# A two-layer graph kernel: weighted sums on GpSimd, zero products and split activations between its loops

## What was changed

- GpSimd makes the weighted sums of chunks 1 to 5, once the inverse weights are there; VectorE keeps chunk 0. VectorE's scale and shift of the chunk before now come after its addition to X.
- TensorE's spin ahead of the first turn goes from 32 to 44 products, the one after the first products from 16 to 12, and two more follow the products of each later group but the last two.
- ScalarE copies one turned group in the middle of each chunk of activations (1 to 4); the first turned group is copied there too, and no longer ahead of chunk 1.

```diff
-    SPIN = 32
+    SPIN = 44
...
+        def weighted_sums(b0, b1):
+
+            return (T1[:, b0:b1, :].rearrange("p b (h d) -> p b h d", h=HEADS),
+                    sums[:, b0:b1, 0:D].rearrange("p b (h d) -> p b h d", h=HEADS),
+                    sums[:, b0:b1, D:MSG].rearrange("p b (h a) -> p b h a", a=1).to_broadcast([P, b1 - b0, HEADS, DH]))
...
             rows_to_float()
+            pool.wait_ge(s_inverse, 1)
+            for b0, b1 in NORMS[1:]:
+                nc.gpsimd.tensor_tensor(*weighted_sums(b0, b1), ALU.mult).then_inc(s_weighted, 1)
...
             act.wait_ge(s_list1, 16)
+            root_of1(0)
+            act.wait_ge(s_scale1, 1)
+            activate1(*NORMS[0]).then_inc(s_act[1], 1)
             kept_t = kept_u = 0
-            root_of1(0)
-            activate1(0)
-            keep_turned4(0)
-            kept_t = 1
-            for n, (b0, b1) in enumerate(NORMS):
-                if n + 1 < len(NORMS):
-                    root_of1(n + 1)
-                if n + 2 < len(NORMS):
-                    activate1(n + 1)
-                while kept_t < len(TURN4) and TURN4[kept_t][1] <= b1:
+            for n in range(1, len(NORMS) + 1):
+                turned_by = NORMS[n - 1][1]
+                if n < len(NORMS):
+                    root_of1(n)
+                if n < len(NORMS) - 1:
+                    b0, b1 = NORMS[n]
+                    act.wait_ge(s_scale1, n + 1)
+                    activate1(b0, (b0 + b1) // 2)
+                    if kept_t < len(TURN4) and TURN4[kept_t][1] <= turned_by:
+                        keep_turned4(kept_t)
+                        kept_t += 1
+                    activate1((b0 + b1) // 2, b1).then_inc(s_act[1], 1)
+                while kept_t < len(TURN4) and TURN4[kept_t][1] <= turned_by:
...
-            spin(SPIN // 2)
+            spin(12)
             turn4(1)
             for t in range(1, len(TURN4)):
                 if t + 1 < len(TURN4):
                     turn4(t + 1)
                 products4(t)
+                if t + 2 < len(TURN4):
+                    spin(2)
...
-            v.link(nc.vector.reciprocal(weights, weights))
+            nc.vector.reciprocal(weights, weights).then_inc(s_inverse, 1)
...
-                v.link(nc.vector.tensor_tensor(X[:, cut, :], X[:, cut, :], T1[:, cut, :], ALU.add))
+                if n:
+                    dve.wait_ge(s_weighted, n)
+                nc.vector.tensor_tensor(X[:, cut, :], X[:, cut, :], T1[:, cut, :], ALU.add).then_inc(s_xw, 1)
+                if n:
+                    scale_and_shift(n - 1)
+                dve.wait_ge(s_xw, n + 1)
...
+            dve.wait_ge(s_inverse, 1)
+            v.link(nc.vector.tensor_tensor(*weighted_sums(*NORMS[0]), ALU.mult))
             dve.wait_ge(s_dinv, 1)
             for n in range(len(NORMS)):
-                weighted(n)
-                if n >= 1:
-                    scale_and_shift(n - 1)
                 statistics(n)
...
+            dve.wait_ge(s_weighted, len(NORMS) - 1)
             nc.vector.memset(sums[:, :, :], 0.0).then_inc(s_add[1], 1)
```

More of the change, by code:

```diff
@@ L298, in gnn_kernel @@
         s_scale1 = sem("scale_of_activations1")
+        s_inverse = sem("inverse_weight_sums")
+        s_xw = sem("weighted_sums_added")
+        s_weighted = sem("weighted_sums_made")
         s_t4 = sem("activations1_turned")
@@ L740, in root_of1, with activate1 @@
                 nc.scalar.activation(rstd[:, cut], var[:, cut], ACT.Sqrt, bias=eps[:, 0:1]).then_inc(s_root[1], 1)
-            def activate1(n):
-                act.wait_ge(s_scale1, n + 1)
-                for b in range(*NORMS[n]):
+            def activate1(b0, b1):
+                for b in range(b0, b1):
                     ins = nc.scalar.activation(H[:, b, :], X[:, b, :], ACT.Relu, scale=scale_n[:, b:b + 1],
                                                bias=shift_n[:, b:b + 1])
-                ins.then_inc(s_act[1], 1)
+                return ins
             def keep_turned4(t):
```

## The computation

```python
h = maximum(layernorm(x), 0)
q, k, v = (h[src] @ qW), (h[dst] @ kW), (h[dst] @ vW)          # 4 heads of 24
e = exp(clip(sum(q * k), -10, 10))                             # per edge and head
x = x + h + segment_sum(e / (segment_sum(e, src)[src] + 1e-8) * v, src)
h = maximum(layernorm(x), 0)                                   # second layer
g = h @ W_gcn
deg = segment_sum(1, dst) + 1                                  # self loops added
agg = segment_sum(g[src] * rsqrt(deg[src]) * rsqrt(deg[dst]), dst) + self loop
x = x + mish(agg + b_gcn + h @ W_lin + b_lin)
```

## Where the time went without the edit

| what | us |
|---|---|
| median of three runs | 2450.13 |
| profiled execution, its time / its span | 2454.6 / 2452.5 |
| TensorE busy in the span | 1411.7 (58%) |
| VectorE busy | 1611.3 (66%) |
| ScalarE busy | 856.0 (35%) |
| GpSimd busy | 1598.6 (65%) |
| last additions of the first loop (end) | 1333.15 |
| first gather of the second loop (start) | 1388.54 |
| gathers of the second loop, L506: 832, busy | 787.9 |

### One profiled run, no edit

The page is one execution under the profiler, slowest core; times in us unless marked ns, Lnnn a source line. Parts: engine busy times, 40 slices in busy tenths (PEclk is TensorE's granted clock), DMA queues, the critical chain, the costliest instruction groups (busy, mean ns, idle before and its releaser), DMA issues.

```text
span 2452.5 us, 44834 instructions
## 1 busy us (share of the span) xinstructions
PE 1411.7 (58%) x7749; PEld 1257.2 (51%) x7750; DVE 1611.3 (66%) x6604; ACT 856.0 (35%) x2683; POOL 1598.6 (65%) x1695
## 2 busy tenths in 40 slices
PE   0255677777777777878777645444554444344443
PEld 0133577666667766777776544444443333333332
DVE  9999778787878877888888544444444344334344
ACT  8752356666656544555555300000002200020002
POOL 0000677777777777777774277777777777777774
PEclk9966566766666666777777555555555555555555
DMA  2011322222222222222221211111111111111112
GB/s 58 2 47 47 86 79 79 79 78 78 78 79 79 80 80 80 79 79 79 79 79 44 54 39 39 39 39 40 39 39 40 39 40 39 39 40 39 39 39 65
DMA packets 91727, 140.65 MB, mean 57 GB/s; under 512 B 41200, under 2 KB 64112, under 8 KB 91664
## 3 DMA queue, kind: packets, MB, share of 16 engines
q0 software_dynamic: 67120, 124.14, 19.0%
q1 hardware_dynamic: 23552, 14.73, 2.0%
q10 hardware_dynamic: 992, 1.14, 0.1%
HBM read 128.85 MB, written 11.05 MB: 57 GB/s over the span
## 4 chain that ended last, share of the span: by engine, by line
POOL 35%; issue 21%; DVE 21%; ACT 8%; PE 6%; ACTq 4%; DVEq 3%; DMA 1%; POOLq 0%; SPq 0%
POOL arena L506 31%; DVE arena L1207 4%; DVE arena L1208 4%; DVE sums L1445 4%; ACT arena L653 3%; POOL arena L491 3%; PE psC L987 2%; ACT src_i L697 2%; ACTq L647 2%; PE psB L957 2%; DVE low_hot L1468 1%; DVE hot_b L1463 1%; DVE dst_i L1516 1%; DVEq L1437 1%; DVE src_i L1497 1%
## 5 line engine op out<-in xcount | busy, mean ns | idle before, releaser
L506 POOL DMA_INDIRECT arena<-g_table,pair x832 | 787.9, 947 | 321.2 <-issue 318.1
L491 POOL DMA_INDIRECT arena<-kv_table,partner x832 | 789.4, 949 | 253.5 <-issue 244.0
L1116 PE MATMUL psC<-arena,hot 128*128 x1760 | 441.2, 433 | 577.1 <-SPq L434 551.0
L1116 PEld LDWEIGHTS psC<-arena,hot 128*128 128x128 f32 x1760 | 391.8, 329 | 632.3 <-issue 632.3
L1445 DVE TENSOR_TENSOR sums<-sums,psC 128x100 f32 (+1 forms) x1760 | 442.9, 252 | 408.2 <-PE psC L1116 312.1
L987 PE MATMUL psC<-dst_i,hot 128*128 128x100 f32 x1760 | 358.1, 368 | 133.7 <-DVE dst_i L1516 132.4
L987 PEld LDWEIGHTS psC<-dst_i,hot 128*128 128x128 f32 x1760 | 313.0, 268 | 155.5 <-issue 134.6
L957 PE MATMUL psB<-Q,hotT 128*128 x1768 | 353.4, 366 | 54.6 <-DVE src_i L1480 52.9
L957 PEld LDWEIGHTS psB<-Q,hotT 128*128 128x128 f32 x1768 | 324.9, 275 | 68.9 <-issue 67.4
L653 ACT COPY arena<-arena 128x192 f32 x880 | 244.1, 348 | 125.4 <-issue 85.3
L1429 DVE TENSOR_SCALAR hot<-iota_n,key_l 128x128 f32<-128x128 f32 x880 | 200.5, 300 | 111.5 <-issue 111.5
(11 more groups left out here) (228 smaller groups left out, 1640.0 us busy)
## 6 DMA issues: line engine op xcount, KB each, us to landing
arena<-kv_table,partner POOLq DMA_INDIRECT x832
arena<-g_table,pair POOLq DMA_INDIRECT x832, 2.4
kv_table<-hot SPq DMA_DIRECT2D x10, 480.0 KB, 2.9
g_table<-arena SPq DMA_DIRECT2D x10, 240.0 KB, 2.3
out_x<-arena SPq DMA_DIRECT2D x3, 576.0 KB
list<-pair ACTq DMA_DIRECT2D x1, 832.0 KB, 3.4
rows<-list SPq DMA_DIRECT2D x1, 768.0 KB, 5.1
out_x<-arena SPq DMA_DIRECT2D x1, 528.0 KB
```

Source lines behind the costliest of these rows:

```text
L491: nc.gpsimd.indirect_dma_start(out=kv_ring[:, n % RING, :], out_offset=None, in_=table, in_offset=bass.IndirectOffsetOnAxis(ap=partner[:, ...
L506: nc.gpsimd.indirect_dma_start(out=ring[:, n % RING, :], out_offset=None, in_=table, in_offset=bass.IndirectOffsetOnAxis(ap=pair1[:, n, 1: ...
L1116: mm = nc.tensor.matmul(psC[p][:, j * D:(j + 1) * D], hot[:, g, j, :], row, start=True, stop=True)
```

## Forecast, written ahead of the run

GpSimd's gathers bound the second loop, whose start waits for TensorE's last products. Clock saving of 3.5 us, earlier start and fewer waits, less ScalarE's loss, gave about 4.5 us sooner: 2445.5 us, range 2439 to 2454.

## Timing with the edit

The edit hardly moved the run time (+0.20%).

The changed kernel takes 2456.1 us (median of 16 runs, 2453.93 to 2458.28), the kernel before 2450.26 us in the same session (16 runs, 2446.3 to 2457.19). The ratio is 1.0020, with a 95% interval of 1.0013 to 1.0027: slower by 3 to 7 us.

The account below looks back on a forecast made before the run.

Parts of the forecast that it names:

- GpSimd is idle there: Passage between the loops: GpSimd has room for the weighted sums, estimated at 1.9 to 2.3 us per chunk.
- early enough even if doubled: GpSimd's sums in the passage, 1.9 to 2.3 us per chunk, would come in time even at twice that.
- can start some 2 us earlier: ScalarE's chunks, since the first two of five sums VectorE sheds (about 5.4 us in all) sit ahead of them.
- The strongest adverse case: Tail: clock stays at half, about eight groups take 3.4 us instead of 2.5, kernel about 2455 us; slower overall had 0.22.
- The saving on VectorE: Passage: VectorE sheds five weighted sums, about 5.4 us in all, letting chunks start some 2 us earlier.
- ScalarE's loss: First turned group copied after half a chunk of activations, delaying products, twelve spins and second turn; costs part of 2 us.
- The gain set against it: Later copies amid ScalarE's chunks remove TensorE's waits for them, like the one of 3.33 us.
- The clock step: TensorE's tail: two spins per group bring full clock for most of it, groups 2.51 to some 2.0 us, saving 3.5.
- the end moves with the first gather: Second loop, bound by GpSimd's gathers: kernel end moves one for one with its first gather, at 1388.54 us.

## Review

### Why the prediction was wrong

Forecast were 2445.5 us and a faster kernel; it came out at 2456.1 us, slower by a ratio of 1.0020 (1.0013 to 1.0027).

**The main cause, which the prediction didn't have: GpSimd's sums hold VectorE off.** The passage between the loops begins with VectorE's degrees instruction and ends with the first gather. The step that failed is that the weighted sums cost nothing on GpSimd ("GpSimd is idle there", and its sums "early enough even if doubled") and that the chunks "can start some 2 us earlier". The sums were early enough, 1.5 to 2.1 us each where 1.9 to 2.3 were estimated. But while they ran, five of the first chunk's seven VectorE instructions with two tensor inputs ahead of its root waited for the end of a GpSimd instruction; the other two ran between two sums and after the last. The addition to X took 2.05 us instead of 0.56, a product of four columns 1.73 instead of 0.16. The first chunk's shift, for which ScalarE's first activations wait, came 12.37 us after the degrees instead of 6.53: 5.84 us later, not 2 earlier. With the sums and their order put back on VectorE and the rest of the change kept, the first shift was at 6.54 us again, the passage at 52.13 instead of 57.70 us, and the kernel at 2450.64 us, as fast as before (0.9998, 0.9989 to 1.0007). With nothing but the sums moved to GpSimd, and the order that goes with them, the kernel was slower (1.0017, 1.0007 to 1.0026). The strongest adverse case that the prediction named, a clock that stays at half, gave about the right time, 2455 us, by the wrong mechanism: the granted clock in the tail, the stretch from 1366 to 1384 us, was 0.84.

The Trainium skill has this in "SBUF — State Buffer", section "Who interferes with whom": a VectorE instruction with two SBUF inputs contends with a GpSimd instruction that reads SBUF, through a shared read interface, and one with at most one input, outside the modes that use both of VectorE's ports, doesn't. The trace agrees: the statistics with their one input kept their 0.74 us between instructions stretched to 2.05 and 0.88. When GpSimd only copied, reading one tensor, beside an unchanged VectorE, VectorE's addition went from 0.56 to 1.22 us, as that rule has it too.

**The saving on VectorE was real, later than forecast and smaller than the loss.** The sums taken off VectorE reduced the delay chunk by chunk: 5.84, 4.73 and 3.54 us at the shifts of the first three chunks, against the profile before. The first shift had nothing to gain: in the new order the addition to X of the second chunk stands ahead of it, 0.95 us, where the second chunk's weighted sum stood before, 0.95 us as well.

**ScalarE's loss was foreseen, and grew with the late first chunk.** The prediction expected the late copy of the first turned group to cost part of the 2 us. At the fourth chunk's shift the delay jumped from 3.54 back to 5.85 us: ScalarE sat 2.45 us waiting for the second turned group, whose turn stood behind twelve spins that began only after the late first products. With the sums on VectorE the same wait was 0.67 us, so the late first chunk and the new order made it together. The gain set against it was small: in that kernel TensorE's 3.33 us wait for the second turned group's copy was 0.23, but it waited 4.72 us instead of 0.67 for the copy of the first, and VectorE's last chunk started at 38.57 us, within the 37.81 to 39.40 of three executions of the kernel before.

**The clock step was right about the clock and wrong about its worth.** Groups in the tail fell from 2.51 to 1.74 us, better than the 2.0 forecast. But the term, 3.5 us from seven groups, was read against an execution with the tail at half clock throughout. Two other executions of the unchanged kernel were granted 0.59 and 0.66 in about the same stretch, and needed 16.35 and 14.29 us from the start of the last chunk's activations to the first gather, beside 16.36 in the profile read. In the three kernels with the spins it is 13.55 to 13.56 us; in the two of them with ScalarE's new order TensorE waits 1.79 us there for VectorE's copies, which come after its activations of the last chunk. So against the unchanged kernel 0.7 to 2.8 us were to be had in the passage. Two kernels without spins in the tail, those with GpSimd's sums alone and with GpSimd's copies, needed 14.06 and 13.14 us, so even this worth isn't firm. The spins alone gave a kernel as fast as before, a ratio of 0.9998 (0.9988 to 1.0007).

**What stays open.** That the end moves with the first gather held within 1.8 us: from the first gather to the end of the span the eight profiles need 1062.8 to 1064.6 us. The passage accounts for 2.2 to 4.0 us of the loss, by which execution of before it is held against (55.47, 54.16, 53.69 us), and the changed kernel has only one profile. The medians differ by 5.8, the interval allows 3.2 to 6.6. The end of the first loop alone moves by 2.5 us between profiles (degrees at 1331.26 to 1333.79), so a rest of up to 3.6 us isn't assigned. No run has ScalarE's new order alone.

### What to carry to other kernels

An idle GpSimd is no free helper for VectorE: in this kernel multiplications and copies on it, which read and write SBUF, made VectorE's instructions with two tensor inputs wait for the end of a GpSimd instruction, the tiny ones too. So place such work where VectorE isn't on the critical path, or beside instructions with one input, and price it at up to one GpSimd instruction for each two-input instruction that it meets: here five were stretched by 0.7 to 1.6 us each. A clock read from one profile is one draw: before a gain is built on a stage at half clock, read a second execution of the same kernel.

### What the runs showed of the hardware

- The wait is per instruction, not for the whole series. VectorE got in between two back-to-back GpSimd sums: the second sum is recorded from 1334.64 us, VectorE's weighted sum ends at 1335.10, and this sum of 960 columns took 2.13 us, the one with a single four-column instruction ahead of it 1.80.
- GpSimd's sum of 960 columns took 1.80 us at the least, VectorE's 1.15. The Trainium skill ("GPSIMD Engine Reference", section "3.1 Elementwise — side-by-side cycle accounting") gives a ratio of 1.96 for an addition of 2048 columns; the trace has 1.57 for this multiplication at 960.
- With two zero products of 512 columns in each group, the granted clock of the tail was 0.83 to 0.95 in three profiles; without them it was 0.50 to 0.66 in five.
